# Products that nobody reads, issued by TensorE before its waits and at the ends of blocks, in a four-layer graph network

## The edit

A helper `stay_awake(pe, g, bank, n)` issues n float16 products of 128x128 by 128x512 from AT into a PSUM bank whose content nobody needs at that point. It is called in front of waits and at ends of blocks: in the attention preludes, in gat8h (28) and gat3h (22) behind the first rows, in gat1h, in both uses of `normalise_elu` (at the start, at the end, and in the second use also once for each tile), in both MLPs, in the gate weights, at the end of the gated steps (12), and in the batch norm (4 and 20). `normalise_elu` gets a bank of its own for it. Nothing else is changed; no result is read from these products. Two waits of TensorE are new: for `exp_ok` in the prelude and for `y_ok` in the MLP.

```diff
--- before.py
+++ after.py
@@ -914,12 +914,16 @@
                 mm = pe.transpose(ag[0][:, t * 2 * H:(t + 1) * 2 * H], rows[:, t * 128:(t + 1) * 128],
                                   g.ident[0:2 * H, 0:2 * H])
             mm.then_inc(dn_mm, 1)
+            stay_awake(pe, g, ag[1], 5)
             pe.wait_ge(top_ok, 1)
             pe.matmul(ag[1][:, 0:4 * H], g.ones[0:2 * H, :], dtop[:, :, :], start=True, stop=True).then_inc(topb_mm, 1)
             for t in range(early, NT):
                 wh(t)
+            pe.wait_ge(exp_ok, 3)
+            stay_awake(pe, g, sb_[2], 6)
             pe.wait_ge(max_ok, 1)
             pe.transpose(ag[0][0:1, 0:128], absmax[:, 0:1], g.ident[:, :]).then_inc(max_mm, 1)
+            stay_awake(pe, g, sb_[2], 8)
 
         @block.scalar
         def _(act):
@@ -1056,6 +1060,12 @@
             c_.step(dve.tensor_tensor(b.row[32:32 + H, :], rowf[:, :], b.row[0:H, :].bitcast(F32), ALU.subtract))
 
 
+def stay_awake(pe, g, bank, n):
+
+    for _ in range(n):
+        pe.matmul(bank[:, 0:512], g.AT[:, 0, 0:128], g.AT[:, 0, 0:512], start=True, stop=True)
+
+
 def hold(eng, sem, value, passed):
 
     eng.wait_ge(sem, value)
@@ -1134,6 +1144,7 @@
 
             for c in range(C):
                 rows(0, 0, c)
+            stay_awake(pe, g, ag[0], 28)
             pe.wait_ge(pad_ok, 4)
 
             def head(h, e, follow):
@@ -1375,6 +1386,7 @@
                 for q, (a, w) in enumerate(CHV):
                     mm = pe.matmul(row[e][:, q, 0:w], sel[e][:, :], b.row[:, a:a + w], start=True, stop=True)
                 mm.then_inc(row_mm, 1)
+            stay_awake(pe, g, ag[0], 22)
             pe.wait_ge(pad_ok, 4)
 
             def head(h, e, follow):
@@ -1575,6 +1587,7 @@
             pe.wait_ge(sel_ok, 1)
             for c, (a, wd) in enumerate(CH):
                 pe.matmul(rows[c][:, 0:wd], sel[:, :], b.row[0:33, a:a + wd], start=True, stop=True).then_inc(s_mm, 1)
+            stay_awake(pe, g, bank[0], 5)
             for c in range(3):
                 if c == 1:
                     pe.wait_ge(row_ok, 3)
@@ -1764,6 +1777,7 @@
         B = 3
         xn, e, y = (s.sb(k, [128, B, HO], F32) for k in ("xn", "e", "y"))
         tp = [s.ps(f"tp{i}", [128, F, 128], F32) for i in range(3)]
+        idle = s.ps("idle", [128, 512], F32)
         minus1 = s.sb("minus1", [128, 1], F32)
         v, xn_ok, neg_ok, exp_ok, y_ok, turned, out = (
             s.sem(k) for k in ("v", "xn_ok", "neg_ok", "exp_ok", "y_ok", "turned", "out"))
@@ -1828,7 +1842,10 @@
 
         @block.tensor
         def _(pe):
+            stay_awake(pe, g, idle, 4 if check_symmetry else 6)
             for t in range(NT):
+                if not check_symmetry:
+                    stay_awake(pe, g, idle, 1)
                 pe.wait_ge(y_ok, t + 1)
                 if t >= 3:
                     pe.wait_ge(out, t - 2)
@@ -1843,6 +1860,7 @@
                 mm.then_inc(agree_mm, 1)
                 pe.wait_ge(less_ok, 1)
                 pe.transpose(both[0:1, 256:384], surplus[:, 2:3], g.ident[:, :]).then_inc(less_mm, 1)
+            stay_awake(pe, g, idle, 4)
 
 
 def mlp_norm(nc, g, tag, weights, func, loads, gate=None):
@@ -1915,10 +1933,16 @@
                 mm.then_inc(y_mm, 1)
                 if t == 0:
                     pe.wait_ge(z_ok, len(blocks))
+                if t == 5:
+                    stay_awake(pe, g, bank[3], 8)
                 if t >= 5 and t % 2 == 1:
                     turn((t - 5) // 2)
             for n in range((NT - 6) // 2 + 1, len(pairs)):
+                if n == len(pairs) - 1:
+                    pe.wait_ge(y_ok, NT)
+                    stay_awake(pe, g, bank[4], 5)
                 turn(n)
+            stay_awake(pe, g, bank[4], 4)
 
         @block.scalar
         def _(act):
@@ -2087,6 +2111,8 @@
                         mm = pe.transpose(bank[t % 4][:, f * 128:(f + 1) * 128], g.hT[:, f, t * 128:(t + 1) * 128],
                                           g.ident[:, :])
                     mm.then_inc(turned, 1)
+            pe.wait_ge(lo_ok, len(prods))
+            stay_awake(pe, g, bank[4], 3)
             pe.wait_ge(nlo, NT)
             for side in range(sides):
                 for m in range(6):
@@ -2306,6 +2333,7 @@
             begin(0, 0)
             begin(0, 1)
             each_step(pe, whole)
+            stay_awake(pe, g, sums[0], 12)
 
         @block.sync
         def _(sp):
@@ -2531,6 +2559,7 @@
         def _(pe):
             pe.wait_ge(w_in, 32)
             pe.transpose(back[1][:, 0, 0:4], gb[:, :], g.ident[0:4, 0:4]).then_inc(gb_mm, 1)
+            stay_awake(pe, g, back[0][:, :, :].rearrange("p q f -> p (q f)"), 4)
             for t in range(NT):
                 pe.wait_ge(hp_ok, t + 1)
                 k = rows(t)
@@ -2538,6 +2567,7 @@
                     mm = pe.transpose(turned[f][t // 4][:, (t % 4) * 128:(t % 4) * 128 + k],
                                       hp[0:k, t, f * 128:(f + 1) * 128], g.ident[0:k, 0:k])
                 mm.then_inc(turn_mm, 1)
+            stay_awake(pe, g, back[0][:, :, :].rearrange("p q f -> p (q f)"), 20)
             for n, (t0, kk) in enumerate(pairs):
                 pe.wait_ge(hn_ok, 2 * (t0 // 4 + 1))
                 if n >= 2:
```

## What the kernel has to compute

```python
h = jnp.maximum(_layernorm(x, axis=-1), 0.0)
x = x + _L0_gnn_ref(h, adj, W)    # cosine attention: softmax over neighbours of Wh Wh^T / norms
...
x = x + _L1_gnn_ref(h, adj, ...)  # graph attention, 8 heads of 64, elu; 1 head of 256, elu; a two-layer MLP
...
x = x + _L2_gnn_ref(h, adj, ...)  # five gated steps: adj @ (state W_in), adj^T @ (state W_out), three gates; MLP
...
x = x + _L3_gnn_ref(h, adj, ...)  # graph attention, 8 heads of 32, batch norm over nodes, relu

# one attention (all heads share the mask adj > 0):
e = leaky_relu(src[:, None] + dst[None, :]); e = where(adj > 0, e, -9e15)
out = softmax(e, axis=-1) @ Wh
```

## Baseline

| | |
|---|---|
| median of 3 runs | 1174.36 us (1173.3 to 1175.32) |
| profiled execution | 1172.78 us, its span 1171.0 us |
| PE (TensorE matmul) busy | 979.5 us, 84% |
| DVE (VectorE) busy | 743.1 us, 63% |
| ACT (ScalarE) busy | 503.6 us, 43% |
| POOL (GpSimd) busy | 253.2 us, 22% |
| mean granted TensorE clock | 0.928 |

### One profiled run, no edit

How to read it: one execution, slowest core, us unless ns; L and a number is a source line. 1 busy time by engine, 2 the same in 40 slices (tenths; PEclk the granted TensorE clock), 3 DMA queues, 4 the chain that set the end, 5 groups by cost and what they waited for, 6 DMA issues and landing times. The chain is left out here.

```text
span 1171.0 us, 20094 instructions
## 1 busy us (share of the span) xinstructions
PE 979.5 (84%) x7735; PEld 689.4 (59%) x7735; DVE 743.1 (63%) x1234; ACT 503.6 (43%) x873; POOL 253.2 (22%) x192
## 2 busy tenths in 40 slices
PE   5679955799998687979799899998999967469883
PEld 4558822699997555837545455454554535268883
DVE  4666466898986647737415645356463537599964
ACT  5653234667663644553323333233332324444532
POOL 1000001688883000020000000000000020168870
PEclk9889987899999798979889999999999989779997
DMA  8000010000000100050000000000000000000001
GB/s 299 9 1 1 1 38 0 1 1 0 0 1 2 29 1 1 1 154 9 1 1 1 0 0 0 0 0 1 0 0 0 1 15 6 1 2 1 0 3 49
DMA packets 14634, 18.45 MB, mean 16 GB/s; under 512 B 4346, under 2 KB 12434, under 8 KB 14556
## 3 DMA queue, kind: packets, MB, share of 16 engines
q1 hardware_dynamic: 14284, 17.20, 4.4%
q10 hardware_dynamic: 272, 0.26, 0.1%
HBM read 16.07 MB, written 1.39 MB: 15 GB/s over the span
## 5 line engine op out<-in xcount | busy, mean ns | idle before, releaser
L1305 DVE SCALAR_TENSOR_TENSOR gat8h_neg<-gat8h_row,gat_hj,g_AT 128x586 f16<-128x586 f32 (+1 forms) x176 | 146.8, 914 | 20.3 <-PE gat8h_ag L1161 15.6
L1152 PE MATMUL gat8h_ag<-gat8h_vv,gat8h_neg 128*128 128x260 f16 x792 | 146.1, 276 | 10.3 <-ACT gat8h_vv L1253 10.3
L1154 PE MATMUL gat8h_ag<-gat8h_vv,g_AT 128*128 128x130 f16 x792 | 141.2, 221 | 0.0
L2227 PE MATMUL steps_sums<-g_AT,ggnns_nm 128*128 128x512 f16 (+1 forms) x660 | 131.7, 359 | 9.6 <-DVE ggnns_nm L2452 6.8
L2254 PE MATMUL steps_gate<-steps_uv,ggnns_gw 128*128 128x512 f16 (+1 forms) x540 | 115.1, 354 | 0.0
L1532 DVE SCALAR_TENSOR_TENSOR gat3h_neg<-gat3h_row,gat_hj,g_AT 128x1354 f16<-128x1354 f32 x72 | 110.7, 1617 | 6.1 <-ACT gat3h_copied L1491 5.6
L1395 PE MATMUL gat3h_ag<-gat3h_vv,gat3h_neg 128*128 128x132 f16 x968 | 94.2, 224 | 20.5 <-DVE gat3h_neg L1532 9.0
L2227 PEld LDWEIGHTS steps_sums<-g_AT,ggnns_nm 128*128 128x128 f16 x660 | 64.4, 99 | 74.6 <-DVE ggnns_nm L2452 8.1
L1395 PEld LDWEIGHTS gat3h_ag<-gat3h_vv,gat3h_neg 128*128 128x128 f16 x968 | 89.7, 99 | 25.2 <-DVE gat3h_neg L1532 11.0
L1396 PE MATMUL gat3h_ag<-gat3h_vv,g_AT 128*128 128x66 f16 x968 | 93.3, 195 | 0.0
L1152 PEld LDWEIGHTS gat8h_ag<-gat8h_vv,gat8h_neg 128*128 128x128 f16 x792 | 77.6, 98 | 23.3 <-DVE gat8h_neg L1305 10.6
(11 more groups left out here) (414 smaller groups left out, 2023.4 us busy)
## 6 DMA issues: line engine op xcount, KB each, us to landing
cos_space<-in_adj_dram SPq DMA_DIRECT2D x6, 677.0 KB, 16.0
cos_early<-in_adj_dram SPq DMA_DIRECT2D x4, 677.0 KB, 10.8
out_dram<-g_x SPq DMA_DIRECT2D x5, 256.0 KB
g_x<-in_x_dram SPq DMA_DIRECT2D x2, 512.0 KB, 5.1
l_mw<-in_L_lin_dram SPq DMA_DIRECT2D x2, 512.0 KB, 4.0
pre_wst<-in_r_WT_dram SPq DMA_DIRECT2D x1, 768.0 KB, 6.7
pre_wst<-in_z_WT_dram SPq DMA_DIRECT2D x1, 768.0 KB, 8.5
pre_wst<-in_h_WT_dram SPq DMA_DIRECT2D x1, 768.0 KB, 9.6
```

The lines of the kernel that those rows point to most:

```text
L1152: pe.matmul(out[:, 0:4 * V1], neg[c][:, t, off:off + 128], vv[e][:, t, 0:4, :], start=t == 0, stop=False)
L1154: pe.matmul(out[:, 2 * V1:4 * V1], g.AT[:, t, i * 128:(i + 1) * 128], vv[e][:, t, 4:6, :], start=False, stop=False)
L1305: dve.scalar_tensor_tensor(out=neg[c][:, t, 0:valid[c]], in0=line(c), scalar=hj[:, t, bass.ds(h, 1)], in1=g.AT[:, t, starts[c]:starts[c] + ...
L2227: mm = pe.matmul(sums[number[("sum", c, m)] % 2][:, 0:w], nm[p][:, t, f * 128:(f + 1) * 128], adj[:, t, a:a + w], start=t + p == 0, stop=t ...
```

## Expected

TensorE's half-clock restarts were taken to cost time: 21 us at 13 restarts plus 2 us for row broadcasts, 60% of 23 us giving about 14 us, less perhaps 1 us: net 13 us, 1161 us, range 1152 to 1170 us.

## On the chip

Change in run time: -0.54%.

The kernel after takes 1168.01 us (median of 5, 1163.52 to 1172.14) beside 1175.32 us for the kernel before (median of 5, 1173.3 to 1176.56). The ratio is 0.9946, 95% interval 0.9919 to 0.9972: faster by 0.54%, some 6.3 us by the ratio (the medians differ by 7.3 us), where 13 us were forecast. In a second session the same kernel took 1165.3 us (7 runs) beside 1173.27 us (27 runs), ratio 0.9932 (0.9905 to 0.996).

What follows compares the result with a forecast made beforehand.

Steps and rivals of the forecast that it cites:

- The direction and the mechanism: Where the change acts, TensorE restarts at half clock; eight gate products took 5.47 us at half clock, 2.75 us at full.
- 13 restarts: Preludes twice each, first heads of gat8h and gat1h, first elu, both MLPs, gates, steps, batch norm tail: 21 us lost.
- row broadcasts: Broadcasts of rows that the heads wait for, counted as 2 us more beside the 21 us of the restarts.
- 60% of that: Share of 23 us expected to come back as time of the whole kernel, about 14 us.
- The price: Idle products mostly hide under waits; where the clock stays low a few delay real products, perhaps 1 us in all.
- the second elu: Clock 0.50 there, but ScalarE busy for 3.88 of 4 us, so only the MLP behind it was to gain.
- the narrow heads: Said to be bound by VectorE; no separate size given.
- the longest gaps: Before gat8h's rows and the second MLP: products leave four or more idle microseconds, in which the clock falls again.
- the restarts of the gates: Start of the gates: eight products at half clock instead of full, one restart losing 2.7 us.
- of the steps: Start of the gated steps: a clock of 0.53 loses 1.9 us.
- The size of the idle products: Each some 0.25 us at full clock, twice that at half; 28 in gat8h 7 to 12 us, 20 in batch norm 4 to 9.
- The strongest way to the other side: Too few products to hold the clock, overruns in gat8h, batch norm tail and several blocks: about 1181 us; slower 0.05.

## Afterwards

### Why the gain was half of what was forecast

**The main cause of the outcome.** The kernel is 0.54% faster, 1168.01 us beside 1175.32 us, because TensorE restarts at full clock behind several of its waits. It did not gain the 13 us of the forecast because the idle products delay real ones in the MLPs and the gates, and because part of the time won was only spent in the next wait for another engine or a transfer. With the same idle products cut from 512 columns to 16, so that their number and their waits stay but TensorE is busy with them for a tenth of the time (983.6 us in all, against 979.5 before and 1019.3 with the full products), the kernel took 1171.71 us beside 1173.27 us for the kernel before (ratio 0.9985, 0.9968 to 1.0002), and the granted clock was 0.929, as before the change (0.928); with the full products it was 0.953 to 0.957 and the ratio 0.9946 and 0.9932. The Trainium skill says in "TensorE: Matmul & The Clock Gate", Part 1, that the throttled rate is the default and that activity releases it. The traces agree: the eight first products of the gates took 5.47 us before and 2.83 us after.

**The direction and the mechanism: right.** It was forecast that products in front of waits would hold the clock up and that the products behind would take half the time. The first batch of products in the first MLP took 19.13 us instead of 21.10, the second batch of the first attention prelude 8.85 instead of 10.55, the first batch of the last prelude 5.42 instead of 6.91, the transposes at the very end 4.0 us from start to end instead of 5.2.

**How much comes back at the restarts: right in the sum, partly by luck.** The prediction counted 13 restarts at some 1.6 us (its list names 14 places), added 2 us for row broadcasts and took 60% of that, about 14 us. In the trace of the kernel after, eight batches behind waits had become shorter: by 1.70 us (first prelude), some 1.6 (first head of gat8h), 1.68 (gat1 prelude), 1.97 and 1.69 (first MLP), 2.64 (gates), 1.49 (last prelude), 1.2 (end): 14.0 us. The 1.69 us is not on the list and is not shown to come from the change. It stands behind a wait of 2.36 us in the kernel before; with the products cut to 16 columns that wait was 0.31 us, and the batch behind it took the same 3.62 us as with full products; it took 3.62 us too in a kernel that has no idle products ahead of it at all, only those at the ends of the MLPs and in the gates. Without that batch the sum is 12.3 us. Still at half clock were the start of the first elu, of the second batch of the gat1 prelude (15.77 us after, 15.76 us before), of gat1h, of the steps in this trace, and of the second MLP.

**The price, and the step from a faster batch to a shorter stage: wrong, and this is the step that failed.** About 1 us was put down for idle products that push a real one back, and 60% of the time of the restarts was counted as time of the whole, with a share left out for the second elu, the narrow heads and the longest gaps, but none for other stages in which TensorE would only reach its next wait sooner. The touched stages together were only 4.1 us shorter in the trace (2.6 us of the span, and 1.5 us that the untouched stages up to the first layer norm took longer), so that some 10 us of the 14 were given back or absorbed:
- The second MLP took 35.1 us instead of 30.9. Of these 4.2 us, 2.75 lie at its end: the five idle products before its last transposes are under no wait, for the operand of those transposes is there. They ran at half clock (2.34 us), and with the four behind them the last pair of transposes is 5.28 us from the next block instead of 2.53. The other 1.4 us lie in its first batch, for a reason that stays open (see below). With the sets at the ends of both MLPs left out, the second MLP took 30.97 us. Eight traces were taken, of the two kernels, of the kernel after once more and of five variants. Over the second MLP and the prelude behind it, the four that have these products at full width took 63.4 to 63.8 us, the four others 60.9 to 61.3: a net loss of 2.5 us, though the prelude itself gains 1.5.
- The gates gained 2.64 us at the start and 0.20 us as a stage. The change has a third new wait, for the last weights of VectorE; the description of the change speaks of two, and the prediction priced neither this one nor the small products behind it. TensorE waited there for 1.66 us, where it waits 1.04 us without it, and 0.82 us of idle products followed. With the gate stage put back alone it took 18.28 us instead of 21.30, or 19.45 in the second trace of the kernel after. But leaving them out did not make the whole faster, 1167.21 us: where the idle products at the end of this stage kept the clock full up to the gated steps, these took 368.0 to 368.2 us (three traces), and 369.7 to 371.0 us where they started at half clock (five traces).
- The first MLP gained 1.97 and 1.69 us at two batches and 2.47 us as a stage. The 1.97 us of its first batch were absorbed: the first transposes of the stage came 17.6 us behind VectorE's first reduction of the gate weights in all eight traces, and VectorE waited for the transfer of these weights. With 16 columns the first batch took 21.07 us and the stage 48.21 us; with full products but none at the ends of the MLPs they took 19.13 and 48.22 us. In the trace of the kernel before the reduction began 16.5 us into the stage, in the others 14.4 to 15.1 us, so that its 52.05 us and the stage's gain are in part a late transfer in that one trace.
- The gat1 prelude gained 1.68 us in its first batch and then waited 1.02 us for VectorE. The second elu was paced by ScalarE, as forecast, and took 12.48 us instead of 12.38. The first elu became 0.35 us longer by the four products at its end.

What the largest of these come to was measured: only the products at the ends of the MLPs and in the gates, put on the kernel before, gave 1173.4 us beside 1173.87 (ratio 0.9997, 0.9978 to 1.0016). All others without these gave 1167.48 us beside 1173.87 (ratio 0.9946, 0.9929 to 0.9963), as much as the whole change within the intervals. So the two sets to which the restarts of the gates (priced at 2.7 us), of the steps (1.9 us) and of the last prelude belong bring nothing that shows on balance.

**The size of the idle products: right.** They were priced at 0.25 us at full clock and twice that at half: five took 1.25 and 2.34 us. (By that price 28 at half clock make 14 us and 20 make 10, not the 12 and 9 that the prediction gives as its upper ends; both sets ran at full clock.) The forecast that the 28 of gat8h and the 20 of the batch norm would hide was right: 7.26 us under a wait of 10.3, and 4.48 us under one of 5.1.

**The strongest way to the other side: it did not come.** It was a clock that isn't held and products that overrun their waits, 1181 us in all. Both occur, but in the ends of the MLPs and the gates, not in gat8h or the batch norm, and cost less than the rest brings.

**What stays open.** The first products of the second MLP took 12.4 to 12.8 us in the four traces that have the full-width idle products at its end, and 11.2 to 11.4 us in the four that have not, although they run before those. It is the clock, which in the kernel after stayed at 0.50 for the first six microseconds and in the kernel before for some three; no run shows why. So 1.4 us of the loss of the second MLP has no shown cause. How often the weights of the gates arrive as late as in the one trace of the kernel before was not measured either. Whether the single places add up as the traces say was not tried: one trace of a stage that is open to chance differs from the next by 1 to 3 us.

### What to carry to other kernels

Idle products pay where they stand under a wait that ends later than they do and where TensorE bounds the work behind; put in front of a product whose operand is there, or at a block's end that TensorE ends last, they cost their own time, and twice that if the clock has fallen. Count as the gain only what the stage behind can use: a restart at full clock may only meet the next wait for VectorE, ScalarE or a transfer, as the first batch of the first MLP did. Test such a set by itself: the one at the ends of the MLPs and in the gates held the largest restart and brought nothing.

### What the runs showed of the hardware that was not expected

- Five idle products and a wait of 1.6 us do not hold the clock up in every place. In the gat1 prelude the four microseconds behind the gap had a clock of 0.57, as in the kernel before, although five products of 1.25 us had been put in front of it. At the end of the second MLP it fell to half before the five products began, and they ran at half clock themselves.
- Where the clock changes differs from run to run in stages with the same instructions: the untouched cosine attention took 123.1 to 129.1 us in eight traces, with the granted clock of 40 to 56 us at 1.00 in the kernel before and 0.79 in the slowest:

```profile
40.00:56.00 16.00, 12.02 (x86) 9.39 (x86) 10.01 (x29) 12.96 (x26) 0.00 (x0) 1.00 0.00 0
```

```profile
40.00:56.00 16.00, 14.32 (x85) 11.51 (x86) 8.43 (x25) 10.18 (x19) 0.00 (x0) 0.79 0.00 0
```

The first window is of the kernel before, the second of the one with the gate stage put back. The Trainium skill, "TensorE: Matmul & The Clock Gate", Part 1, says that the monitor's window runs freely and that the count of slow products varies with its phase from run to run. These traces agree in that the stage varied by 6 us with the same instructions. It is part of why the profiled execution showed 2.6 us of a gain whose medians differ by 7 to 8 us: 2.1 us of the difference lie in the cosine attention, which took 125.79 us in it and 123.69 us in the kernel before.
